# A new order of normalisation, routing, gates and evictions at the end of an eight-core transformer kernel

## The diff under test

It moves instructions within the engines' lists. In the attention, the last step's maximum and subtraction are parted, with the low parts of the heads between them; the last exponential moves behind the copies of turned probabilities; the copies of the experts' high parts move one step later, and the last reciprocal moves into the feed-forward. In the feed-forward, the roots of the second group are split into a beginning and three Newton steps, spread over chunks 4 to 6 and put after the gate products; turning the rows moves from chunk 6 to 7, the router from 8 to 9, routing from chunks 10 to 12 (seven steps each) to 11 to 14 (five each), and the turned gates from chunk 13 to the end of 15. No arithmetic changes.

```diff
--- before.py
+++ after.py
@@ -511,6 +511,21 @@
             self.link(dve, vector.scalar_tensor_tensor(out=newton, in0=r, scalar=-0.5, in1=r, op0=ALU.mult, op1=ALU.mult))
             self.link(dve, vector.tensor_tensor(newton, newton, var, ALU.mult))
             self.link(dve, vector.scalar_tensor_tensor(out=r, in0=newton, scalar=1.5, in1=r, op0=ALU.add, op1=ALU.mult))
+
+    def begin_roots(self, dve, i):
+        c, vector = self.c, self.c.nc.vector
+        tiles = slice(i * G, (i + 1) * G)
+        self.link(dve, vector.tensor_scalar(c.var_eps[:, :], c.stats[:, tiles, 1], EPS, None, ALU.add))
+        self.link(dve, vector.tensor_scalar(c.root_bits[:, :], c.var_eps[:, :].bitcast(I32), 1, None, ALU.arith_shift_right))
+        self.link(dve, vector.tensor_scalar(c.rstd[:, tiles].bitcast(I32), c.root_bits[:, :], -1.0, ROOT_GUESS,
+                                            ALU.mult, ALU.add))
+
+    def newton_step(self, dve, i):
+        c, vector = self.c, self.c.nc.vector
+        r, newton = c.rstd[:, i * G:(i + 1) * G], c.newton[:, :]
+        self.link(dve, vector.scalar_tensor_tensor(out=newton, in0=r, scalar=-0.5, in1=r, op0=ALU.mult, op1=ALU.mult))
+        self.link(dve, vector.tensor_tensor(newton, newton, c.var_eps[:, :], ALU.mult))
+        self.link(dve, vector.scalar_tensor_tensor(out=r, in0=newton, scalar=1.5, in1=r, op0=ALU.add, op1=ALU.mult))
 
     def take(self, dve, i, twice=False):
         self.moments(dve, i)
@@ -1132,15 +1147,21 @@
         act.wait_ge(*Y_done.at((i + 1) * Q))
         nc.scalar.activation(yT[:, :], y_bank, ACT.Copy).then_inc(*yT_kept.add())
 
-    def maxima(n):
+    def largest_of(n):
         dve.wait_ge(*S_done.at(n + 1))
         nc.vector.tensor_reduce(neg_max[:, n % 2, :], segments(s_bank.rearrange("p h c -> p (h c)")),
                                 axis=AX.X, op=ALU.max, negate=True).then_inc(*max_ready.add())
+
+    def take_off_largest(n):
         dve.wait_ge(*max_ready.at(n + 1))
         if n >= 2:
             dve.wait_ge(*T_done.at(2 * n - 2))
         nc.vector.tensor_tensor(segments(prob[:, n % 2, :]), segments(s_bank.rearrange("p h c -> p (h c)")),
                                 per_segment(neg_max[:, n % 2, :]), ALU.add).then_inc(*S_read.add())
+
+    def maxima(n):
+        largest_of(n)
+        take_off_largest(n)
 
     def total_of(n):
         dve.wait_ge(*exp_done.at(n + 1))
@@ -1199,6 +1220,9 @@
 
         def keep_output(self):
             keep_output(NG - 1)
+
+        def inverse(self):
+            inverse_of(NS - 1)
 
         def keep_low_heads(self, n):
             keep_low_heads(n)
@@ -1359,18 +1383,21 @@
         for n in range(NS if following else NS - 1):
             keep_probs(n, 0)
             keep_probs(n, 1)
+            if not following:
+                for m, k in {1: [(0, 0)], 2: [(1, 0)], 3: [(0, 1)], 4: [(1, 1), (0, 2)], 5: [(1, 2)]}.get(n, []):
+                    experts.keep_high(act, m, k)
+                if n == NS - 2:
+                    exponentials(NS - 1)
             keep_heads(n)
             if n + 3 < NS:
                 keep_projection(n + 3, 0)
-            if n + 2 < NS:
+            if n + 2 < NS - (not following):
                 exponentials(n + 2)
             if n + 3 < NS:
                 keep_projection(n + 3, 1)
             if n == Q:
                 keep_output(0)
             if not following:
-                for m, k in {0: [(0, 0)], 1: [(1, 0)], 2: [(0, 1)], 3: [(1, 1), (0, 2)], 4: [(1, 2)]}.get(n, []):
-                    experts.keep_high(act, m, k)
                 continue
             if n == NS - 2:
                 follow((0, 0), (1, 5))
@@ -1398,6 +1425,11 @@
                 add_output(0, y_bank)
                 dve.wait_ge(*out_read.at(1))
                 scales.moments(dve, 0)
+            if n == Q + 1 and not following:
+                largest_of(NS - 1)
+                keep_low_heads(n)
+                take_off_largest(NS - 1)
+                continue
             if n + 2 < NS:
                 maxima(n + 2)
             if n == 0:
@@ -1406,7 +1438,7 @@
                 scales.roots(dve, 0)
                 normalise_group(nc, dve, c, NG, xh_ready, xt_done)
             keep_low_heads(n)
-            if n + 2 < NS - (not following):
+            if n + 2 < NS:
                 totals(n + 2)
         if following:
             add_output(NG - 1, last_turned)
@@ -1415,7 +1447,6 @@
         normalise_group(nc, dve, c, NG, xh_ready, xt_done)
         total_of(NS - 1)
         split_transposed(nc, dve, c, NG, NG % 2, xT_ready, xT_split)
-        inverse_of(NS - 1)
 
     return Stage(nc, tensor, scalar, vector, gpsimd=gpsimd, sync=sync, rest=None if following else Rest())
 
@@ -2118,7 +2149,7 @@
         for k in range(3):
             experts.keep_low(pool, experts.DOWN, k)
         for b in range(CHUNKS):
-            if b == 5:
+            if b == 7:
                 split_lo(1, 1)
             low_part(b)
 
@@ -2217,19 +2248,19 @@
         for a in range(EARLY, CHUNKS):
             gate(a)
             up(a)
-            if a == 6:
+            if a == 7:
                 pe.wait_ge(*before_it.done)
                 transpose_group(nc, pe, c, bank, 1, xh_ready, xt_done)
-            if a == 8:
+            if a == 9:
                 router(1, 1)
-            if a == 13:
-                turn_gates(1)
             if a == 21:
                 turn_output(0)
             for b in spreads(a):
                 spread_gates(b)
             for b in downs(a):
                 down(b)
+            if a == 15:
+                turn_gates(1)
         for b in range(CHUNKS - LAG, CHUNKS):
             down(b)
         turn_output(NG - 1)
@@ -2282,12 +2313,12 @@
             silu_of(a)
             for b in spreads(a - 1):
                 high_part(b)
-            if a == 7:
+            if a == 8:
                 keep_transposed(nc, act, c, bank, 1, 1, xt_done, xT_ready)
                 split_hi(1, 1)
             if a == 10:
                 exponents(1)
-            if a == 13:
+            if a == 15:
                 keep_gates(1)
         for b in spreads(CHUNKS - 1):
             high_part(b)
@@ -2348,6 +2379,7 @@
 
         scales = TokenScales(c, sem)
         ch = shift_logits(0)
+        before_it.inverse()
         before_it.keep_low_heads(6)
         dve.wait_ge(*gates_zero.at(1))
         dve.wait_ge(*e_ready.at(1))
@@ -2369,25 +2401,28 @@
         scales.moments(dve, 1)
         for a in range(EARLY, CHUNKS):
             weigh_up(a)
-            if a == 4:
-                scales.roots(dve, 1)
-                normalise_group(nc, dve, c, 1, xh_ready, xt_done)
-            if a == 9:
+            if a == 10:
                 ch = shift_logits(1)
                 steps = route(1, ch)
-            if a == 10:
+            if a == 11:
                 dve.wait_ge(*e_ready.at(2))
-            if a in (10, 11, 12):
-                for _ in range(min(7, len(steps))):
+            if 11 <= a <= 14:
+                for _ in range(min(5, len(steps))):
                     steps.pop(0)()
-                if a == 12:
+                if a == 14:
                     ch.close()
-            if a == 14:
+            if a == 16:
                 gates_rest(1)
             if a == 22:
                 add_output(0)
             for b in spreads(a):
                 weigh_gate(b)
+            if a == 4:
+                scales.begin_roots(dve, 1)
+            if a in (4, 5, 6):
+                scales.newton_step(dve, 1)
+            if a == 6:
+                normalise_group(nc, dve, c, 1, xh_ready, xt_done)
         add_output(NG - 1)
 
     return Stage(nc, tensor, scalar, vector, gpsimd=gpsimd, sync=sync)
```

## The computation

```python
# L3 attention: 16 heads of 64, queries from x (128 wide), keys and values from cond (96 wide)
q, k, v = x @ w_q, cond @ w_k, cond @ w_v
attn = softmax(einsum('bqhd,bkhd->bhqk', q, k) * scale)
x = x + einsum('bhqk,bkhd->bqhd', attn, v) @ w_out + b_out
# L3 feed-forward: 8 experts of 176, the best 2 by softmax, and a shared expert of 352 with a sigmoid
h = layernorm(x)
scores = softmax(h @ gate_w.T); w = scores * top2(scores)
g, u = split(einsum('nh,eih->nei', h, experts_gate_up))
out = einsum('neh,ne->nh', einsum('nei,ehi->neh', silu(g) * u, experts_down), w)
shared = silu(h @ shared_gate_w.T) * (h @ shared_up_w.T) @ shared_down_w.T
x = x + out + sigmoid(h @ shared_expert_gate_w.T) * shared
```

## Baseline

| what | value |
|---|---|
| time, median of 3 runs | 516.48 us (515.27 to 518.3) |
| profiled execution | 517.65 us, span of its slowest core 516.3 us |
| spans of the 8 cores | 506.9 to 516.3 us |
| mean granted TensorE clock of the cores | 0.949 to 0.976 |
| TensorE matmul busy | 463.8 us (90%) |
| VectorE, ScalarE, GpSimd busy | 359.4 us (70%), 277.5 us (54%), 163.2 us (32%) |
| chain that ended last | TensorE 67%, VectorE 18%, ScalarE 7% |
| last feed-forward | gate product of the first chunk starts at 423.81 us, last addition ends at 514.2 us |
| routing steps of VectorE | 0.15 to 0.19 us each; a few took 1.1 us or more |

### Its profile

One profiled execution on the slowest core, in us unless ns is written; L12 is line 12 of the kernel. 1 busy time (PEld: TensorE's weight loads), 2 busy tenths in 40 slices (PEclk: granted clock), 3 DMA queues, 4 the chain that ended last, 5 costly groups with the idle time before them and its releaser, 6 DMA issues.

```text
span 516.3 us, 12349 instructions; the slowest of 8 cores (506.9 to 516.3 us)
## 1 busy us (share of the span) xinstructions
PE 463.8 (90%) x5178; PEld 347.7 (67%) x5178; DVE 359.4 (70%) x807; ACT 277.5 (54%) x456; POOL 163.2 (32%) x117
## 2 busy tenths in 40 slices
PE   3979979999899998899989979898989979797996
PEld 3757859989576763465568755495668867575884
DVE  4799783655757718796689953679878887757553
ACT  2445474465455535435777656544777737463452
POOL 2255411424400001221223210044228712553554
PEclk9999989999989669799999998999999979898999
DMA  8800104000000000001220101000231200000000
GB/s 220 255 1 1 31 18 143 1 2 0 2 3 3 3 1 1 0 1 28 67 63 3 43 3 41 0 1 1 62 97 46 69 1 1 1 1 0 1 22 20
DMA packets 7629, 16.24 MB, mean 31 GB/s; under 512 B 1755, under 2 KB 3259, under 8 KB 7318
## 3 DMA queue, kind: packets, MB, share of 16 engines
q1 hardware_dynamic: 7574, 15.45, 9.9%
HBM read 14.93 MB, written 0.52 MB: 30 GB/s over the span
## 4 chain that ended last, share of the span: by engine, by line
PE 67%; DVE 18%; ACT 7%; issue 4%; DMA 2%; POOL 1%; SPq 0%; DVEq 0%; ACTq 0%; POOLq 0%
PE bank L477 6%; PE bank L1861 5%; PE bank L480 5%; PE bank L341 5%; PE bank L479 4%; PE bank L344 4%; PE bank L1078 3%; PE bank L1052 3%; PE bank L1060 2%; DMA woL<-in_L0wo 2%; PE bank L1506 2%; PE bank L1534 2%; DVE xh L436 2%; PE bank L1095 2%; PE bank L2460 2%
## 5 line engine op out<-in xcount | busy, mean ns | idle before, releaser
L1247 POOL TENSOR_TENSOR probL<-probL,invL 128x1024 f32<-128x1024 f32 x16 | 30.4, 1903 | 59.8 <-DVE invL L1152 59.8
L2114 POOL TENSOR_TENSOR h_loM<-hM,h_hiM 126x512 fp32r<-126x512 f32 x28 | 36.0, 1293 | 33.1 <-ACT h_hiM L2253 33.1
L1861 PEld LDWEIGHTS bank<-w2T,hM 128*128 128x128 f32 x288 | 35.7, 197 | 3.3 <-ACT hM L1907 1.4
L1861 PE MATMUL bank<-w2T,hM 128*128 128x128 f32 x288 | 36.2, 281 | 1.0 <-ACT hM L1907 1.0
L1907 ACT ACTIVATE hM<-bank,ahead_scales 128x512 f32<-128x512 f32 x36 | 23.1, 685 | 25.6 <-PE bank L480 25.6
L341 PE MATMUL bank<-ctx,ahead_first 96*128 96x512 f32 x64 | 32.8, 637 | 1.8 <-ACT keys L350 1.7
L2338 DVE TENSOR_TENSOR tM<-bank,siluM 126x512 f32<-126x512 f32 x28 | 19.3, 690 | 20.2 <-PE bank L480 20.0
L1843 POOL TENSOR_TENSOR accM<-accM,partM 128x512 f32<-128x512 f32 x16 | 20.6, 1284 | 39.7 <-DVE partM L1929 39.4
L344 PE MATMUL bank<-ahead_first,ctx 96*128 96x512 f32 x64 | 30.5, 599 | 1.1 <-ACT values L350 1.1
L2247 ACT ACTIVATE siluM<-bank 126x512 f32<-126x512 f32 x28 | 16.7, 598 | 25.3 <-PE bank L480 25.0
L1128 ACT ACTIVATE headT_hiL<-bank 128x512 fp32r<-128x512 f32 x32 | 17.4, 595 | 24.0 <-PE bank L1078 24.0
(11 more groups left out here) (279 smaller groups left out, 1300.8 us busy)
## 6 DMA issues: line engine op xcount, KB each, us to landing
ahead_second<-in_L0w SPq DMA_DIRECT2D x2, 1152.0 KB, 14.0
ahead_second<-in_L3owner SPq DMA_DIRECT2D x1, 661.5 KB, 5.1
ahead_second<-in_L3gate SPq DMA_DIRECT2D x2, 315.0 KB, 3.0
ahead_second<-in_L3up SPq DMA_DIRECT2D x2, 315.0 KB, 3.8
ahead_second<-in_L3down SPq DMA_DIRECT2D x2, 315.0 KB
x<-in_x SPq DMA_DIRECT2D x2, 256.0 KB, 6.5
wqL<-in_L0wq SPq DMA_DIRECT2D x1, 512.0 KB, 4.9
woL<-in_L0wo SPq DMA_DIRECT2D x1, 512.0 KB, 10.2
```

Source lines behind the costliest of these rows:

```text
L1247: nc.gpsimd.tensor_tensor(segments(prob[:, n % 2, :]), segments(prob[:, n % 2, :]), per_segment(inv[:, n % 2, :]), ALU.mult).then_inc(*pro ...
L1861: last = nc.tensor.matmul(y_bank[ex % NY][:, t * D:(t + 1) * D], h[:, (n + j) % NH, t * P:(t + 1) * P], W2[:, 2 * ex + j, :], start=(t == ...
L2114: nc.gpsimd.tensor_tensor(h_lo[:, b % SLOTS, :], h[:, b % 3, :], h_hi[:, b % SLOTS, :].bitcast(F32), ALU.subtract).then_inc(*lo_ready.add())
```

## On the chip

New time over old: 1.0078, so slower.

The changed kernel takes 520.56 us against 516.7 us (medians of 20 runs of each): a ratio of 1.0078, with a 95% interval of 1.0062 to 1.0094, so 3.9 us slower. The forecast was 511.5 us. All ratios leave out the few runs in which the cores of one die ran slower at a lower granted clock (two of the changed kernel, three of the one before). The ratio of each later run is to the kernel before as measured together with it (516.53 or 516.25 us).

The account below looks back on a forecast made before the run. Matmuls on TensorE set the time while fed, so gaps and the low clock behind them count: 1.5 + 1.5 + 4.0 - 1.4 = 5.6 us gained, taken as 5, giving 511.5 us, range 508.3 to 515.2 us.

Parts of the forecast that it names:

- The attention tail gains 1.5 us: Attention tail: TensorE's 2.25 us wait for turned probabilities nearly goes, but it waits for normalised rows instead; 1.5 us gained.
- Roots behind the first weighted chunk keep 1.5 of 5.2 us: Second gap, 3.81 us plus 1.4 us of low clock: chunk goes ahead of roots, transposes wait some 2 us; 1.5 us gained.
- Five routing steps fit in a chunk of 2.3 us: Third gap, 3.66 us for the gates: five steps of about 0.2 us fit beside VectorE's two products; 4 us gained.
- Slow steps: Routing, third gap: slow steps and a late exponential together keep 1.2 us of the loss.
- The rest of the gates makes a new stall of 1.4 us at chunk 16: After chunk 16's up product: a product of 0.7 us and the rest of 0.68 us stall TensorE, 1.4 us lost.
- New gaps may bring back a low clock: Allowance on the whole sum: new gaps may bring back a low clock, so 5 us is taken of 5.6 us.
- The other side: Rival: gaps before transposes and at chunk 16 each bring 1.5 us of low clock, routing starves TensorE 2 us; 515.0 us.

Follow-up runs that it names:

- roots part alone: The kernel before with only roots split over chunks 4 to 6, rows turned at chunk 7, routing as before: 520.85 us, ratio 1.0086.
- that part alone: The kernel before with only the attention changes (last maximum and subtraction parted, last exponential behind the copies, last reciprocal in the feed-forward): 516.32 us, ratio 0.9995.
- routing part alone: The kernel before with only router at chunk 9, five steps in each of chunks 11 to 14, gates turned at the end of 15: 515.88 us, 0.9994.

## Looking back

### Why the prediction was wrong

The forecast was 5 us faster (511.5 us); the kernel became 3.9 us slower (520.56 against 516.7 us, ratio 1.0078). **The main cause** is that the change puts the second group's inverse roots and normalised rows, small VectorE instructions between SBUF tensors, beside GpSimd's forming of the low parts of chunks, and VectorE is held up there until GpSimd's instruction ends. Before, they ran in one piece while GpSimd was idle. A Newton step of 0.16 us took 1.15 us, twice, and the rows 2.09 us for 1.12 us: 3 us more on VectorE, and TensorE stood for 4.17 us before the transposes, where the rows are turned. With GpSimd's low part cut to 8 of 512 columns in just the four chunks that fall on this work, the steps took 0.16 us, the wait 2.19 us, and the kernel 517.14 us (ratio 1.003): 2.5 of the 3.9 us. The rest goes with the low parts over the routing steps and with the clock behind the waits: with all low parts cut, the new order took 510.73 us and the old one 511.61 us (0.9894 and 0.9892 of the kernel before), equal within intervals of some 0.4% to each side. With the roots part alone on the kernel before, it took 520.85 us (1.0086), but some 2.7 us of that come of a wait that the full change does not have, since the router stood one chunk earlier.

Point by point:

- *The attention tail gains 1.5 us, since TensorE waits for rows in place of probabilities.* The mechanism held: the wait of 2.25 us fell to 0.22 us, a wait of 1.69 us for rows came, and the first gate product starts 1.1 us sooner, though 0.7 us of this were there before the tail. The size was off: 0.6 us went again in the first four chunks at a lower clock, and that part alone measured 516.32 us, a ratio of 0.9995 (0.9972 to 1.0018).
- *Roots behind the first weighted chunk keep 1.5 of 5.2 us, as the same VectorE work ends near 447.9 us.* This is the main step that failed, by its sign. "The same work" was taken at the durations that it had while GpSimd was idle. From the product of chunk 4 (its start at 437.61 us) to the end of the rows (448.25 us) it took 10.6 us, where the forecast had 7.8 us; with the four low parts cut it took 7.7 us. The wait before the transposes, forecast at some 2 us, was 4.17 us, and 2.19 us with the cut. Chunks 4 to 8 took 17.04 us for 14.78 us: 2.3 us lost in place of 1.5 us gained, and 13.70 us with the cut, a gain of 1.1 us.
- *Five routing steps fit in a chunk of 2.3 us, and 4 us are gained.* This step failed too, for the same reason. The gap of 3.66 us did shrink to 1.14 us, but chunks with routing took 3.3 us: one step in each was held, at 1.27, 1.17, 1.13 and 1.15 us, each under a low part. Chunks 10 to 18 took 27.85 us for 25.53 us, 2.3 us lost, where 2.6 us of gain were forecast with the stall below taken off. "Slow steps" were in the sum as a guess inside 1.2 us; the trace before already showed three of them in the second group's routing, at 1.26, 1.13 and 1.14 us, each ending with an instruction of GpSimd, and their cause was not asked for. Read rightly, they would have priced the roots too. Nor would the gain have come without them: with all low parts cut, the old order waited only 1.78 us for the gates, and the new order 1.76 us for their rest instead, so chunks 10 to 18 took 21.78 us in the old order and 22.75 us in the new.
- *The rest of the gates makes a new stall of 1.4 us at chunk 16.* Right in kind and near in size, 1.57 us. The routing part alone measured 515.88 us, 0.9994 (0.9974 to 1.0015), where 2.6 us of gain were forecast for it.
- *New gaps may bring back a low clock, 0.6 us.* Undersized. On the profiled core the granted clock was 0.53 from 476 to 487 us, behind the waits of 1.14 and 1.57 us, and 0.65 from 448 to 452 us, behind the 4.17 us. A granted clock of 0.53 means nearly all of the stretch at 1.2 GHz, the lower of the two levels. As a mean of the eight cores, by their timelines from 405 us on, TensorE's idle time rose from 13.2 to 15.5 us and the 512-column matmuls that ran at the lower level from 23 to 29; at 0.43 us for 0.23 us each these are 1.2 us. The long spell behind chunk 16 is not the order's alone: four of the eight cores have 19 such matmuls in chunks 10 to 18, the profiled one among them, and the other four 6 to 8, at the same instructions. With the routing part alone no core had more than 6 there. Why the clock stays low longer on one core, or in one order, than in another is not settled by these runs.
- *The other side, 515.0 us,* counted on low clock and starved routing, and had no way for VectorE's own instructions to become longer; so the range missed. Its own terms, 3 us of low clock and 2 us of starving off a gain of 5.6 us, leave 515.9 us, which lies outside the stated range as well.

That it is the overlap, and not merely the new place of the transposes, is shown by the cut, which leaves every place as it is. The new place has a price too: 2.2 us of wait are left with the cut. But the old place had 3.8 us there.

The Trainium skill, "SBUF — State Buffer", section "Who interferes with whom", says that VectorE and GpSimd share a pair of SBUF ports, held as an exclusive lock; that a VectorE instruction with two SBUF inputs contends with a GpSimd instruction that reads SBUF, one in a two-port mode with GpSimd altogether, and one with at most one SBUF input outside those modes with none; and that whoever issues first keeps the pair for the whole instruction. The trace agrees: the held Newton step reads two SBUF tensors and ended at 440.97 us with the low part that had started 0.18 us ahead of it, and the product with one input in PSUM kept its 0.69 us beside a low part. The rows and the step of the sigmoid, held too (2.09 us for 1.12 us, 1.27 us for 0.17 us), have one tensor input; in which mode they ran, no trace here shows.

### What to carry to other kernels

Before moving a run of short VectorE instructions to where another stage works, look at what GpSimd does in the new place: a step of 0.16 us may be worth the length of one GpSimd instruction there, about 1 us. Such a hold-up is no idle time in a profile, but a longer instruction; compare the longest with the usual duration of each line, and the ends with GpSimd's. If steps must be spread among chunks, their number and the likelihood that each meets GpSimd set their price, not their busy time; one unbroken stretch beside an idle GpSimd can be the cheaper wait.

### What the runs showed of the hardware that was not expected

- A VectorE instruction on 4 elements per partition took 1.14 to 1.16 us instead of 0.16 us beside a GpSimd subtraction of 1.3 us, on all eight cores and at the same step of the program.
- In a dependent chain of such steps about one was held for each low part, whatever its operation (a step of the sigmoid with one tensor input, 1.27 us; a product of gates, 1.15 us), so four chunks of five steps met four hold-ups where three chunks of seven had met two (the low part of the first of the three, at 460.39 us, fell where VectorE stood idle).
- The removal of the low parts was worth 5.6 us to the old order too (0.9 us of it at the last chunk), although GpSimd was busy for 32% of the time only and TensorE waited for a low part just once, for 0.6 us.
